# Sampled attention: interpolate the gathered rows first, then multiply 640 columns by queries and weights

**Profiler page.** How to read it: one execution, slowest core, us unless ns; L and a number is a source line. 1 busy time by engine, 2 the same in 40 slices (tenths; PEclk the granted TensorE clock), 3 DMA queues, 4 the chain that set the end, 5 groups by cost and what they waited for, 6 DMA issues and landing times. The chain is left out here.

```text
span 1627.6 us, 26091 instructions
## 1 busy us (share of the span) xinstructions
PE 1129.7 (69%) x9332; PEld 733.3 (45%) x9332; DVE 1013.8 (62%) x2979; ACT 608.7 (37%) x1145; POOL 587.4 (36%) x685
## 2 busy tenths in 40 slices
PE   1467878798777993676564599778768977866620
PEld 0333434343335981566564388333338943322200
DVE  2455776866743435699999466445542435678897
ACT  0123534443333541676473233044424512433300
POOL 7033323314152553011122544111354531266675
PEclk8578989997888995555555699888959987877555
DMA  4920000000004212554450122140012210032232
GB/s 113 338 63 1 1 1 1 1 1 14 1 27 138 73 60 80 136 140 105 119 133 19 43 62 62 53 127 1 15 38 63 73 56 13 6 90 80 82 104 80
DMA packets 74247, 106.22 MB, mean 65 GB/s; under 512 B 11501, under 2 KB 55712, under 8 KB 71616
## 3 DMA queue, kind: packets, MB, share of 16 engines
q1 hardware_dynamic: 59968, 72.16, 15.9%
q0 software_dynamic: 14144, 32.32, 6.5%
HBM read 77.10 MB, written 27.33 MB: 64 GB/s over the span
## 5 line engine op out<-in xcount | busy, mean ns | idle before, releaser
L859 POOL DMA_INDIRECT y_d<-arena,goal x138 | 133.2, 965 | 174.6 <-DVE arena L942 101.6
L1722 DVE CUSTOM_DVE_ANT_0 arena<-ps,far 128x512 f32<-128x512 f32 (+3 forms) x256 | 116.4, 488 | 62.9 <-PE ps L1407 61.4
L2061 POOL DMA_INDIRECT wide<-in_w_ud,arena x128 | 130.1, 1016 | 69.6 <-issue 36.5
L3002 PE MATMUL ps<-wide,arena 78*128 78x32 bf16 x3840 | 110.8, 187 | 43.4 <-DVE arena L3227 28.8
L3002 PEld LDWEIGHTS ps<-wide,arena 78*128 78x128 bf16 x3840 | 109.6, 104 | 53.9 <-DVE arena L3227 30.6
L1018 PEld LDWEIGHTS ps<-arena 128*128 128x128 f32 (+1 forms) x1012 | 123.2, 191 | 4.1
L1018 PE MATMUL ps<-arena 128*128 128x128 f32 (+1 forms) x1012 | 123.6, 274 | 0.0
L1324 POOL TENSOR_SCALAR_AFFINE_SELECT arena<-arena 128x520 f32<-128x520 f32 (+1 forms) x64 | 41.4, 659 | 156.1 <-ACT arena L1595 156.0
L1595 ACT ACTIVATE arena<-ps 128x1024 f32<-128x1024 f32 x80 | 78.4, 1022 | 51.3 <-PE ps L1428 51.3
L1407 PE MATMUL ps<-fr 32*128 32x256 f32 (+3 forms) x256 | 83.0, 403 | 15.7 <-DVE arena L1722 14.0
L1009 PE MATMUL ps<-arena 128*128 128x256 f32 x368 | 90.6, 390 | 1.6 <-DVE arena L918 1.6
(11 more groups left out here) (526 smaller groups left out, 2601.8 us busy)
## 6 DMA issues: line engine op xcount, KB each, us to landing
arena<-low_d SPq DMA_DIRECT2D x32, 780.0 KB
xs_d<-zrow SPq DMA_DIRECT2D x1, 10320.0 KB, 36.8
arena<-xs_d SPq DMA_DIRECT2D x69, 129.0 KB, 2.1
arena<-y_d SPq DMA_DIRECT2D x16, 256.0 KB, 3.3
arena<-in_w SPq DMA_DIRECT2D x2, 1408.0 KB, 8.7
y_d<-arena,goal POOLq DMA_INDIRECT x138, 2.3
wide<-in_Wfc SPq DMA_DIRECT2D x1, 2048.0 KB, 11.9
wide<-in_Wproj SPq DMA_DIRECT2D x8, 256.0 KB, 6.8
```

Source lines behind the costliest of these rows:

```text
L859: pool.indirect_dma_start(out=y_d, in_=yb[:, i % 2, c, :], in_offset=None, out_offset=bass.IndirectOffsetOnAxis(ap=goal[:, i % 4, c:c + 1] ...
L1722: ins = nc.vector.tensor_tensor_reduce(junk[:, n % 2, 384 * i:384 * i + w], ps[:, n % 2, 384 * i:384 * i + w], far[:, T - w:T], 1.0, 3 * N ...
L2061: pool.indirect_dma_start(out=rows_g[t % 4][:, h, :], out_offset=None, in_=A["w_ud"], in_offset=bass.IndirectOffsetOnAxis(ap=eidi[:, t % 8 ...
L3002: mm = nc.tensor.matmul(ps[:, 2 * (i % 3) + h // 2, col:col + 4 * HD], ring[m_ % 4][:, h * NK + p_, t % 2 * P:t % 2 * P + P], table[n // 4 ...
```

**Old kernel.**

| what | value |
|---|---|
| time, median of 3 (lowest to highest) | 1629.36 us (1626.34 to 1634.0) |
| the profiled execution: its time, its span | 1629.34 us, 1627.6 us |
| busy over the span: PE, VectorE (DVE), ScalarE (ACT), GpSimd (POOL) | 1129.7, 1013.8, 608.7, 587.4 us |
| first and last start of the queries' product, L3237 | 666.6 and 880.9 us |
| L3237, 1280 columns: number, median | 16, 1484 ns |
| L3263, sum of the weighted values, 1280 columns: number, median | 16, 1486 ns |

**Computes.**

```python
x0 = jnp.floor(ix)
dx = ix - x0
i0 = x0.astype(jnp.int32)
i1 = i0 + 1
w0 = (1.0 - dx)[..., None]
w1 = dx[..., None]
sk = 0.5 * (w0 * _gather_pad0(Kh, i0) + w1 * _gather_pad0(Kh, i1))
sv = 0.5 * (w0 * _gather_pad0(Vh, i0) + w1 * _gather_pad0(Vh, i1))
scores = jnp.einsum('bhqd,bhqkd->bhqk', Qh / math.sqrt(HD), sk)
attn = jax.nn.softmax(scores, axis=-1)
ctx = jnp.einsum('bhqk,bhqkd->bhqd', attn, sv)
```

**Patch.** The gathered rows become the lower row and the step from it to the upper row: GpSimd subtracts one from the other in the table, once a batch. VectorE then forms lower row + dx x step for the keys and for the values (`between`) on 640 columns each, and multiplies by queries and by weights afterwards, also on 640 columns. The shares 1 - dx and the products of weights and shares (`sw`, `s2`) are gone; dx is stored by head group. `gv` now holds all lower values and then all steps, in place of pairs side by side; `between` stands ahead of the wait for the exponential.

```diff
--- before.py
+++ after.py
@@ -2724,11 +2724,10 @@
             at[0] = 0
             ring = [carve(POINTS * HALF // 2, rows=S2 + 1).bitcast(BF16).rearrange("j (r n) -> j r n", r=POINTS) for _ in range(4)]
             start_of = carve(NT, H * NK)
-            raw = carve(NT, H * NK); share = carve(2, NT, H * NK, 2)
+            raw = carve(NT, H * NK); share = carve(2, 4, NT, POINTS)
             pa = carve(NT, H * NK); pb_ = carve(NT, H * NK); pi = carve(NT, H * NK, dt=I32)
             low_rows = carve(T // 2, rows=H * NK).bitcast(BF16)
-            s2 = carve(NT, POINTS, 2)
-            sw = carve(2, NT, POINTS, 2); mx = carve(NT * HG); inv = carve(NT * HG)
+            mx = carve(NT * HG); inv = carve(NT * HG)
             se = [carve(NT, POINTS) for _ in range(2)]; sums = [carve(NT * HG) for _ in range(2)]
             steps = carve(S2 + 1, rows=S2 + 1); half_row = carve(1)
             got = bs0[:, :]
@@ -2831,7 +2830,7 @@
 
             def positions(eng, ch, b):
                 m, less, rm = len1[:, b:b + 1], neglen[:, b:b + 1], rlen1[:, b:b + 1]
-                o3, j0, dx = raw, low[:, b % 2, :, :], share[:, b % 2, :, :, 1]
+                o3, j0 = raw, low[:, b % 2, :, :]
                 ch.link(eng.tensor_scalar(pb_, o3, m, rm, ALU.subtract, ALU.mult))
                 ch.link(eng.tensor_scalar(pb_, pb_, 0.0, less, ALU.is_ge, ALU.mult))
                 ch.link(eng.tensor_tensor(o3, o3, pb_, ALU.add))
@@ -2842,9 +2841,9 @@
                 ch.link(eng.tensor_copy(pb_, pi))
                 ch.link(eng.scalar_tensor_tensor(pa, o3, 0.5, pb_, ALU.mult, ALU.is_lt))
                 ch.link(eng.tensor_tensor(j0, pb_, pa, ALU.subtract))
-                eng.scalar_tensor_tensor(dx, o3, 0.5, j0, ALU.mult, ALU.subtract).then_inc(s1["fix"], 1)
-                eng.wait_ge(s1["fix"], b + 1)
-                ch.link(eng.tensor_scalar(share[:, b % 2, :, :, 0], dx, -1.0, 1.0, ALU.mult, ALU.add))
+                ch.link(eng.scalar_tensor_tensor(pa, o3, 0.5, j0, ALU.mult, ALU.subtract))
+                eng.tensor_copy(share[:, b % 2, :, :, :].rearrange("p g t r -> p t g r"), pa.rearrange("p t (g r) -> p t g r", g=4))\
+                    .then_inc(s1["fix"], 1)
 
             def sync(sp):
                 for b in range(B):
@@ -2879,7 +2878,11 @@
                 def table_step(b, s):
                     if s == 0:
                         pool.wait_ge(free7_act, emptied(place["kv", b])[0])
-                        nc.gpsimd.tensor_tensor(raw_table, raw_table, bias_table, ALU.add).then_inc(s1["rest"], 1)
+                        ch.link(nc.gpsimd.tensor_tensor(raw_table, raw_table, bias_table, ALU.add))
+                        one = keys_of(raw_table)
+                        ch.link(nc.gpsimd.tensor_tensor(one[:, :, 1, :], one[:, :, 1, :], one[:, :, 0, :], ALU.subtract))
+                        one = values_of(raw_table)
+                        nc.gpsimd.tensor_tensor(one[:, :, 1, :], one[:, :, 1, :], one[:, :, 0, :], ALU.subtract).then_inc(s1["rest"], 1)
                     else:
                         pool.wait_ge(s1["tab"], 3 * b + s)
                         if s == 1:
@@ -3118,7 +3121,7 @@
                     src = ps[:, 2 * (i % 3):2 * (i % 3) + 2, 0:2 * NK * 4 * HD].rearrange("p k (r c) -> p k r c", c=4 * HD)
                     M = POINTS * 2 * HD
                     keys = gk[n % 2][:, M * t:M * t + M].rearrange("p (k r e) -> p k r e", k=2, r=2 * NK)
-                    values = gv[n % 2][:, M * t:M * t + M].rearrange("p (k e r s) -> p k r e s", k=2, e=HD, s=2)
+                    values = gv[n % 2].rearrange("p (s t k e r) -> p t k r e s", s=2, t=NT, k=2, e=HD)[:, t]
                     of_values = src[:, :, :, 2 * HD:4 * HD].rearrange("p k r (e s) -> p k r e s", s=2)
                     if t < 2:
                         nc.scalar.copy(keys, src[:, :, :, 0:2 * HD])
@@ -3228,39 +3231,49 @@
 
                 def scores(n):
                     b, g = n // 4, n % 4
-                    gs_ = slice(POINTS * g, POINTS * g + POINTS)
                     dve.wait_ge(s1["out"], 4 * n + 4)
-                    kq = gk[n % 2].rearrange("p (t r e) -> p t r e", t=NT * HG, r=2 * NK)
                     if g == 0:
                         dve.wait_ge(free7_act, emptied(place["qt", b])[0])
                         dve.wait_ge(s1["fix"], b + 1)
-                    ch.link(nc.vector.tensor_tensor(kq, kq, q_rows[b % 3][:, g, :, :].rearrange("p t (h e) -> p (t h) e", h=HG)
-                                                    .unsqueeze(2).to_broadcast([P, NT * HG, 2 * NK, HD]), ALU.mult))
-                    ch.link(nc.vector.tensor_reduce(s2.rearrange("p t r s -> p (t r s)"), gk[n % 2].rearrange("p (r e) -> p r e", e=HD),
-                                                    AX_X, ALU.add))
+                    here = gk[n % 2].rearrange("p (r s e) -> p r s e", s=2, e=HD)
+                    low_key, step_key = here[:, :, 0, :], here[:, :, 1, :]
+                    ch.link(nc.vector.tensor_tensor(step_key, step_key, fraction(b, g).unsqueeze(2).to_broadcast([P, NT * POINTS, HD]), ALU.mult))
+                    ch.link(nc.vector.tensor_tensor(low_key, low_key, step_key, ALU.add))
+                    by_head = low_key.rearrange("p (t r) e -> p t r e", r=NK)
+                    ch.link(nc.vector.tensor_tensor(by_head, by_head, q_rows[b % 3][:, g, :, :].rearrange("p t (h e) -> p (t h) e", h=HG)
+                                                    .unsqueeze(2).to_broadcast([P, NT * HG, NK, HD]), ALU.mult))
                     e_ = se[n % 2]
-                    ch.link(nc.vector.tensor_tensor(s2, s2, share[:, b % 2, :, gs_, :], ALU.mult))
-                    ch.link(nc.vector.tensor_reduce(e_, s2, AX_X, ALU.add))
+                    ch.link(nc.vector.tensor_reduce(e_.rearrange("p t r -> p (t r)"), low_key, AX_X, ALU.add))
                     ek = e_.rearrange("p t (h k) -> p (t h) k", k=NK)
                     ch.link(nc.vector.tensor_reduce(mx, ek, AX_X, ALU.max))
                     nc.vector.tensor_tensor(ek, ek, mx.unsqueeze(2).to_broadcast([P, NT * HG, NK]), ALU.subtract)\
                         .then_inc(s1["shift"], 1)
 
+                def fraction(b, g):
+                    return share[:, b % 2, g, :, :].rearrange("p t r -> p (t r)")
+
+                def per_value(v):
+                    return v.rearrange("p (k r) -> p k r", k=2 * NT).unsqueeze(2).to_broadcast([P, 2 * NT, HD, 2 * NK])
+
+                def values(n):
+                    both = gv[n % 2].rearrange("p (s k e r) -> p s k e r", s=2, k=2 * NT, e=HD)
+                    return both[:, 0], both[:, 1]
+
+                def between(n):
+                    low_value, step_value = values(n)
+                    ch.link(nc.vector.tensor_tensor(step_value, step_value, per_value(fraction(n // 4, n % 4)), ALU.mult))
+                    ch.link(nc.vector.tensor_tensor(low_value, low_value, step_value, ALU.add))
+
                 def weights(n):
-                    b, g = n // 4, n % 4
-                    gs_ = slice(POINTS * g, POINTS * g + POINTS)
                     dve.wait_ge(c["exp"], n + 1)
-                    ch.link(nc.vector.tensor_tensor(sw[:, n % 2, :, :, :], share[:, b % 2, :, gs_, :],
-                                            se[n % 2].unsqueeze(3).to_broadcast([P, NT, POINTS, 2]), ALU.mult))
-                    v = gv[n % 2].rearrange("p (k e r) -> p k e r", k=2 * NT, e=HD)
-                    ch.link(nc.vector.tensor_tensor(v, v, sw[:, n % 2, :, :, :].rearrange("p t (k r) s -> p (t k) (r s)", k=2).unsqueeze(2)
-                                                    .to_broadcast([P, 2 * NT, HD, 4 * NK]), ALU.mult))
+                    low_value = values(n)[0]
+                    ch.link(nc.vector.tensor_tensor(low_value, low_value, per_value(se[n % 2].rearrange("p t r -> p (t r)")), ALU.mult))
                     ch.link(nc.vector.tensor_reduce(sums[n % 2], se[n % 2].rearrange("p t (h k) -> p (t h) k", k=NK), AX_X, ALU.add))
 
                 def outputs(n):
                     b, g = n // 4, n % 4
                     ch.link(nc.vector.reciprocal(inv, sums[n % 2]))
-                    ch.link(nc.vector.tensor_reduce(got, gv[n % 2].rearrange("p (r x) -> p r x", x=2 * NK), AX_X, ALU.add))
+                    ch.link(nc.vector.tensor_reduce(got, gv[n % 2][:, 0:NG_ // 2].rearrange("p (r x) -> p r x", x=NK), AX_X, ALU.add))
                     if g == 0 and b >= 2:
                         dve.wait_ge(turn7, place["o", b - 2] + 1)
                     nc.vector.tensor_tensor(o_rows[b % 2][:, :, 32 * g:32 * g + 32].rearrange("p t (k h e) -> p t k h e", k=2, h=2),
@@ -3304,6 +3317,7 @@
                         normed(3)
                     if 2 * n + 4 < 2 * N_UNITS:
                         chosen(2 * n + 4)
+                    between(n)
                     weights(n)
                     outputs(n)
                     if b + 1 < B and g == 0:
```

**Predicted.** The prediction took VectorE to bound the sampled stage. Its terms, -7.8 us for columns, +0.5 for gaps, -4 for the covered wait and +2 for GpSimd, sum to -9.3 us: 1620 us, 8 times in 10 between 1613 and 1629.

**Effect.** The kernel now needs 0.79% less time.

With the change the kernel takes 1616.17 us (median; before in the same comparison 1630.38 us); the ratio is 0.9921, 95% interval 0.9893 to 0.9949. Measured once more in the experiments it took 1616.15 us, ratio 0.9918, interval 0.9891 to 0.9945. One execution of 2375.84 us was disturbed and is not in the ratio. The profiled execution took 1615.95 us with a span of 1614.1 us (before: 1629.34 and 1627.6 us).

A forecast was written before the change was run, and what follows sets the result against it.

The forecast's parts named there:

- VectorE sets the pace of the stage: Sampled stage, 720 to 780 us: VectorE busy 57.41 of 60 us, so work it drops comes off the time almost in full.
- Fewer columns, -7.8 us: VectorE, per unit: eight instructions on 640 columns replace seven, saving 0.49 us a unit, 7.8 us in 16.
- 2 us against it for GpSimd: GpSimd's two more subtractions a batch and VectorE's additional products exposed to hold-ups add 2 us.
- the forecast way to slower: VectorE's short-piece products or ScalarE's spread copies a quarter slower: 26 us more, near 1646 us; slower by over 0.5%: 0.08.
- The 0.5 us for one more instruction a unit: VectorE: one more instruction a unit costs about 0.03 us of gap, 0.5 us in all.
- Covered wait, -4 us: Values' interpolation ahead of VectorE's wait for the exponential: its 1.64 us cover most of 5.3 us, taking 4 us off.
- ScalarE's copies in another order, taken as free: ScalarE's copies move the same columns in another order, at no cost in time.

**Why the prediction was right, and where it was not.**

Forecast were 1620 us, range 1613 to 1629, faster as the likeliest; measured were 1616.2 us. Range and direction held. The main cause of what the change gave is that VectorE, which sets the stage's pace, has less work there (218.5 us before, 212.5 us after) and does not spend the saving on waiting for ScalarE's exponential, as it now has work ahead of that wait. With the halved columns but without this cover only 3.0 of the stage's 8.0 us remain. The stage's 8.0 us alone, against a forecast sum of 9.3 us, would have given 1622.4 us, which lies in the range too. The other 6.2 us of the kernel's 14.2 us had no term in the forecast, and that they left the time inside the range is luck. The terms, one by one:

**VectorE sets the pace of the stage: right.** It was busy 57.41 of 60 us before. With 640 columns put back into the queries' product (10.7 us of work in that group) the stage grew by 9.3 us; with ScalarE's copies made 19.8 us cheaper it shrank by 1.0 us only.

**Fewer columns, -7.8 us, and 2 us against it for GpSimd: right as VectorE's work, wrong as time by itself.** The interpolated duration, 0.82 us for 640 columns, came true (medians of 814 to 826 ns in all eight groups), and so the forecast way to slower, products that run a quarter slower on short pieces, did not come. The seven instructions that went had 112.7 us in the stage, the eight that came 107.2 us: 5.5 us less, where these two terms make 5.8 us. But the forecast added the columns and the cover of the wait as if each paid by itself. With all columns halved but VectorE waiting for the exponential ahead of the interpolation, the stage took 237.5 us against 240.1 and 240.9 us before: 3.0 us. VectorE waited 7.4 us for the exponential in that kernel, against 5.3 and 6.0 us before; part of what it saves, it waits. The 0.5 us for one more instruction a unit was not measured by itself.

**Covered wait, -4 us: right in kind, and its size depends on what it is measured against.** The interpolation of the values needs no exponential and stands ahead of that wait. The wait fell from 5.3 and 6.0 to 2.5 us, by 2.8 to 3.5 us. More was not to be had: of the 5.3 us, 3.7 us were one single wait, in one unit, and 1.64 us of work cover 1.64 us of it. So about 1.6 us of it and the other 1.6 us could go, 3.2 us, and the forecast's "most of the 5.3 us" set a sum over 15 units against the cover of one. Putting only the wait back ahead of the interpolation raised it from 2.5 to 7.4 us and the stage from 232.5 to 237.5 us. So of the 8.0 us that the sampled stage lost, 5.0 us hang on the cover once the columns are halved. In the other order the split is another: by the run with the queries' product on 1280 columns, the cover alone would give some 2.5 to 2.9 us, an estimate, and the halved columns the rest. Each of the two alone gives some 3 us (the cover's by that estimate), and together they give 8.0 us.

**ScalarE's copies in another order, taken as free: wrong for their duration, right for the time.** The copy of 320 values went from 459 to 749 ns and those of 160 from 317 and 309 to 505 and 451 ns. Before, the lower and the upper value of a pair were written side by side; after, they go to places 640 columns of 4 bytes apart (the prediction said 1280, which is the length of both halves). The run with the pairs restored gave the old durations and nearly the time of the changed kernel (1618.06 us), so the cost lies in ScalarE's slack. The Trainium skill, in "SBUF — State Buffer", section "Door 1: The DMA port swizzle", says that consecutive accesses run at full rate when at least two of them fall into one 16-byte line. These copies agree: pairs side by side 459 ns, single values far apart 749 ns.

**GpSimd against VectorE: the 2 us came, but hardly from the new subtractions.** Two single instructions carry it (number, then shortest, median and longest in ns):

```profile
L3243 DVE TENSOR_TENSOR wide<-wide,wq_rows x16: 824/825/1810, 670.9 to 877.2; 128x640 f32<-128x640 f32 x16
L3265 DVE TENSOR_TENSOR wide<-wide x16: 825/826/1668, 675.4 to 880.7; 128x640 f32<-128x640 f32 x16
```

The eight groups took 2.0 us more than 16 times their medians. The two long instructions ran beside an addition (L2881) and a subtraction (L2890) of GpSimd on 78 x 512 elements that the kernel before has too; beside the new subtractions alone stand only about 0.2 us (970 and 903 ns instead of 826 and 825). What the forecast left out is that VectorE's subtraction of the largest score, 80 columns, which did not change, was held up less than before: 4.4 us in all instead of 6.8 us, with a longest of 0.77 instead of 2.36 us.

Such a hold-up is seen in the timeline of the kernel after (start us, us, engine, line; from 771 us on, lines of VectorE and GpSimd). In the kernel before, a product of 160 columns had taken 1.07 us instead of 0.32 us at this place, beside the same addition:

```profile
771.74 1.26 POOL L2881 TENSOR_TENSOR ws<-ws,kern 78x512 f32<-78x512 f32 x1 [18.91 <-ACT ws L3106]
...
772.07 0.24 DVE L3248 TENSOR_REDUCE arena<-arena 128x16 f32<-128x80 f32 x1
772.34 0.77 DVE L3249 TENSOR_TENSOR arena<-arena 128x80 f32<-128x80 f32 x1
...
773.03 1.54 DVE L3230 TENSOR_SCALAR arena<-arena,row_of 78x5120 bf16<-78x5120 bf16 x1
773.08 2.54 POOL L2883 TENSOR_TENSOR ws<-ws 78x128 f32<-78x128 f32 x1
```

The maximum over one tensor (L3248) ran its 0.24 us beside GpSimd's addition. The subtraction of two tensors (L3249), 0.24 us when undisturbed, took 0.77 us and ended 0.1 us after GpSimd did. The other way round, GpSimd's new subtraction of 128 columns started with VectorE's L3230 and took 2.54 us; its sister L2885 took 0.86 us a little later. The Trainium skill, in "GPSIMD Engine Reference", section "1. Specifications", names contention with VectorE's instructions that have two SBUF inputs; L3249 beside L3248 agrees.

**What the sum had no term for.** The stage gave 8.0 us, the time 14.2 us (1630.38 to 1616.17). In the first pair of profiles the difference stands in the next attention stage: 164.6 us at a granted clock of 0.88, before 172.0 us at 0.82, with the same instructions. A second execution of the changed kernel took 167.8 us there. It is not the change's arithmetic: the kernel with the pairs restored took 171.7 us there. With 10.0 us put in ahead of the sampled stage the later stage took 171.7 us too, and the time rose by 10.2 us.

Inside the stage the difference shows first at two places, 30 to 44 us and 71 to 85 us behind its first product. These are the rows (PEclk is the third number from the end) of the kernel before, of the changed kernel in the execution with 164.6 us, and of the changed kernel in that with 167.8 us:

```profile
1076.60:1091.30 14.70, 12.89 (x44) 5.24 (x44) 8.63 (x23) 4.27 (x6) 3.49 (x3) 0.54 0.00 1
1118.30:1132.30 14.00, 10.07 (x35) 3.99 (x33) 5.04 (x13) 4.80 (x7) 1.49 (x1) 0.63 0.00 1
```

```profile
1071.20:1085.90 14.70, 11.47 (x54) 4.00 (x55) 8.40 (x21) 6.62 (x10) 3.48 (x3) 0.88 0.00 1
1112.90:1126.90 14.00, 12.14 (x67) 5.27 (x68) 4.53 (x13) 7.32 (x10) 0.00 (x0) 0.88 0.00 0
```

```profile
1072.70:1087.40 14.70, 13.23 (x44) 5.36 (x44) 8.29 (x21) 4.28 (x6) 3.48 (x3) 0.54 0.00 1
1114.40:1128.40 14.00, 9.82 (x52) 3.24 (x50) 5.88 (x14) 6.23 (x9) 1.44 (x1) 0.88 0.00 0
```

The five executions of 171.7 to 172.3 us show 0.54 and 0.63 at these places, the one of 167.8 us 0.54 and 0.88, the two of 164.6 us 0.88 and 0.88. The order also follows how the stage's first product falls against the last change of the clock, from 1.2 to 2.4 GHz: that came 0.6 to 0.8 us before the product in the five long ones, 0.3 us before it in the one between, and 0.1 and 0.2 us after it in the two short ones. This is seen in eight profiles and was not tested. If it is the cause, 1 us in the moment of the start decides over 7 us of the stage, the kernel's change matters there only by moving that moment, and one delay of 10 us was too coarse a test. Why the changed kernel's median lay about 14 us lower in both measurements, if its executions meet the good moment more often, stays open. The interval of the result (0.9893 to 0.9949) lies just below the 0.9951 that 8.0 us alone would give, and that of the second measurement of the same kernel (0.9891 to 0.9945) too; that of the kernel with pairs holds the 0.9945 that its stage's 9.0 us give.

**What to carry to other kernels.**

Where an engine that is always busy waits for another one's small result, work of its own that doesn't need that result is worth putting ahead of the wait: here the run that took 1.6 us of work a unit away from in front of it lost 5.0 of 8.0 us. Two savings on the same engine need not add up term by term: less work alone gave 3.0 us, as the engine then waited longer. How much of a wait can be covered is read from the single waits: 1.6 us of work cover no more than 1.6 us of one that lasts 3.7 us. Halving the columns doesn't halve the work when it takes twice as many instructions: it went from 112.7 to 107.2 us. A gain of under 1% in a kernel that runs at a varying granted clock is to be read from the lengths of its stages in two profiles, not from the span alone.

**What the runs showed of the hardware.**

- ScalarE's copy from PSUM, 320 columns a partition: 459 ns with pairs of 4-byte values side by side, 749 ns with each value 2,560 bytes from the one before or after it. VectorE's products on every second column showed no such price (815 to 831 ns on average over 16, and 885 to 888 ns in the two groups where GpSimd holds one or two instructions up, in both layouts).
- GpSimd's subtraction of 128 columns took 2.54 us where VectorE's step rows (L3230, 78 x 5120 bf16) ran beside it, and 0.45 us in the shortest of its four executions.
- VectorE's instructions with two tensors as inputs took up to 1.81 us instead of 0.82 us, and 2.36 us instead of 0.24 us, beside GpSimd's additions and subtractions of 512 columns; a maximum over one input ran beside such an addition in its usual 0.24 us.
- The same stage of the same instructions took 164.6 to 172.3 us over eight profiles, at granted clocks of 0.81 to 0.89; within one kernel it was 164.6 and 167.8 us. In all eight the clock's rise to 2.4 GHz next to the stage's first product orders the lengths: 0.6 to 0.8 us ahead of it at 171.7 to 172.3 us, 0.3 us ahead at 167.8 us, 0.1 and 0.2 us behind it at 164.6 us; that this is the cause was not tested.
